# An FSMN and ternary feed-forward layer on one core: start-up work moved between engines, clearing and filter-weight loads spread

### What is the reference?

```python
xn = (x - mean(x)) / sqrt(var(x) + 1e-5)                 # over the last axis
# branch 1
p = xn @ W1 + bias1
band[t, d] = sum over the last 40 positions of p[., d] * memory_weights[1:, d]
p2 = band + memory_weights[0] * (total(p) - band_sum(p))
attn = p2 @ W2 + bias2
# branch 2
delta = 0.7 * mean(abs(w))
wt = where(w > delta, 1, where(w < -delta, -1, 0))
ffn = einsum('bsd,od->bso', xn, wt * alpha) + bias
out = x + attn + ffn
```

### What was edited?

Work of the start moves between engines. VectorE, not ScalarE, rounds W1 to fp32r. Chunk 1's Newton steps go from POOL to VectorE, and the ternary weights from VectorE (two instructions) to POOL (three). TensorE transposes chunk 1 ahead of the whole feed-forward product of chunk 0, and the tap products ahead of the ternary transposes; ScalarE takes chunk 1's high halves ahead of the tap copies and of chunk 0's feed-forward result. POOL clears T as 6, 2, 3 pieces and then one after each of the first five feed-forward additions (before: 7, 4, 5). T is loaded in two halves of channels, each as soon as its eight pieces are cleared, by 24 DMAs of half the size instead of 12; the filter waits for each half separately. In the last stage, both additions of output chunk 0 come ahead of VectorE's fifth transpose.

```diff
-            sp.wait_ge(T_zeroed, G // GS)
-            for q in range(Q):
-                for lag, rows in enumerate((L, L, LATE)):
-                    sp.dma_start(T[q * L:q * L + rows, :, lag, q % 2, :],
-                                 bass.AP(tensor=taps_dram, offset=q * G * WROW + lag * L, ap=[[1, rows], [WROW, G], [1, L]])
-                                 ).then_inc(T_loaded, 16)
+            for h in range(KH):
+                sp.wait_ge(T_zeroed, (h + 1) * L // GS)
+                for q in range(Q):
+                    for lag, rows in enumerate((L, L, LATE)):
+                        sp.dma_start(T[q * L:q * L + rows, h * L:(h + 1) * L, lag, q % 2, :],
+                                     bass.AP(tensor=taps_dram, offset=(q * G + h * L) * WROW + lag * L,
+                                             ap=[[1, rows], [WROW, L], [1, L]])).then_inc(T_loaded[h], 16)
             sp.dma_start(W2[:, :, :], W2_in.rearrange("(h p) c -> p h c", p=P)).then_inc(W2_loaded, 16)
             sp.dma_start(perm[:, :], perm_in).then_inc(perm_loaded, 16)
...
-            clear_T(range(0, 7))
+            clear_T(range(0, 6))
             pool.wait_ge(xn_first[1], 2)
-            clear_T(range(7, 11))
-            newton(1)
+            clear_T(range(6, 8))
+            pool.wait_ge(w_loaded, 16)
+            pool.wait_ge(delta_done, 2)
+            nc.gpsimd.tensor_scalar(wneg, w, delta[:, 1:2], None, ALU.is_lt).then_inc(wneg_done, 1)
+            nc.gpsimd.tensor_scalar(tern, w, delta[:, 0:1], None, ALU.is_gt).then_inc(wneg_done, 1)
+            pool.wait_ge(wneg_done, 2)
+            nc.gpsimd.tensor_tensor(tern, tern, wneg, ALU.subtract).then_inc(tern_done, 1)
...
             newton(2)
             pool.wait_ge(xn_first[1], 6)
-            clear_T(range(11, G // GS))
+            clear_T(range(8, 11))
             for k in range(CHUNKS):
                 if k + 3 < CHUNKS:
                     newton(k + 3)
                 for u in range(2):
                     add_ffn(k, u)
+                if 11 + k < G // GS:
+                    clear_T([11 + k])
...
-            act.wait_ge(W1_loaded, 16)
-            nc.scalar.activation(W1h[:, :, :], W1[:, :, :], ACT.Copy).then_inc(W1h_done, 1)
...
             root(turn(1), 1)
+            normalise_first(1, 1)
             act.wait_ge(wT_mm, 1)
             nc.scalar.activation(wT[:, :, :], y_ps[1][:, :].rearrange("p (h o) -> p h o", h=KH),
                                  ACT.Copy).then_inc(wT_done, 1)
-            normalise_first(1, 1)
+            x_high(1, [0])
+            root(turn(2), 0)
+            x_high(1, [1])
...
-            act.wait_ge(small_loaded, 16 * 3)
-            take_ffn(0, [0])
-            x_high(1)
-            take_ffn(0, [1])
-            root(turn(2), 0)
-            normalise_first(2, 0)
...
+            act.wait_ge(small_loaded, 16 * 3)
+            take_ffn(0)
+            normalise_first(2, 0)
...
+            dve.wait_ge(W1_loaded, 16)
+            V.tensor_copy(W1h[:, :, :], W1[:, :, :]).then_inc(W1h_done, 1)
             invert(2, 0, b)
...
-            dve.wait_ge(delta_done, 2)
-            V.tensor_scalar(wneg, w, delta[:, 1:2], None, ALU.is_lt).then_inc(wneg_done, 1)
-            dve.wait_ge(wneg_done, 1)
-            V.scalar_tensor_tensor(tern, w, delta[:, 0:1], wneg, ALU.is_gt, ALU.subtract).then_inc(tern_done, 1)
             invert(turn(1), 1)
+            newton_a(turn(1), 1)
+            newton_b(turn(1), 1)
+            newton_c(turn(1), 1)
+            shifts(turn(1), 1)
+            normalise_rest(1, 1)
+            statistics(2, 0)
             to_filter_layout(0, 0)
-            normalise_rest(1, 1)
+            invert(turn(2), 0)
             to_filter_layout(0, 1)
-            statistics(2, 0)
-            x_low(1, [0])
-            invert(turn(2), 0)
-            x_low(1, [1])
+            x_low(1)
             normalise_rest(2, 0)
...
             for k in range(CHUNKS - 1):
                 finish(k, 0)
+                if k == 0:
+                    finish(k, 1)
                 if k + 4 < CHUNKS:
                     from_filter_layout(1, k + 4)
-                finish(k, 1)
+                if k > 0:
+                    finish(k, 1)
...
+            pe.wait_ge(tern_done, 1)
+            for d in range(KH):
+                for o in range(KH):
+                    last = nc.tensor.transpose(y_ps[1][:, d * D + o * P:d * D + (o + 1) * P], tern[:, o, d * P:(d + 1) * P], ident[:, :])
+            last.then_inc(wT_mm, 1)
+            first_transposes(1, 1)
             pe.wait_ge(wT_done, 1)
-            feed_forward(0, [0])
-            first_transposes(1, 1)
-            feed_forward(0, [1])
+            feed_forward(0)
             project(1)
...
                     if n == SETS // KH * SET:
                         pe.wait_ge(p_done[1], CHUNKS)
+                        pe.wait_ge(T_loaded[1], 16 * Q * LAGS)
...
-            pe.wait_ge(T_loaded, 16 * Q * LAGS)
+            pe.wait_ge(T_loaded[0], 16 * Q * LAGS)
```

More of the change, by code:

```diff
@@ L164, in fsmn_ternary_layer @@
         W1h_done, W1l_done, W2h_done, W2l_done = sem("W1h_done"), sem("W1l_done"), sem("W2h_done"), sem("W2l_done")
-        T_zeroed, T_loaded = sem("T_zeroed"), sem("T_loaded")
+        T_zeroed, T_loaded = sem("T_zeroed"), [sem(f"T_loaded{h}") for h in range(KH)]
         pads_done = sem("pads_done")
@@ L271, in newton @@
                 nc.gpsimd.tensor_tensor(square[j][:, :], rinv[j][:, :], rinv[j][:, :], ALU.mult).then_inc(square_done, 1)
-                pool.wait_ge(moments_done, 2 * k)
-                pool.wait_ge(square_done, k)
+                pool.wait_ge(moments_done, 2 * (k - 1))
+                pool.wait_ge(square_done, k - 1)
                 nc.gpsimd.tensor_tensor(newt[j][:, :], vareps[j][:, :], square[j][:, :], ALU.mult).then_inc(product_done, 1)
-                pool.wait_ge(product_done, k)
+                pool.wait_ge(product_done, k - 1)
                 nc.gpsimd.tensor_scalar(newt2[j][:, :], newt[j][:, :], -0.5, 1.5, ALU.mult, ALU.add).then_inc(factor_done, 1)
-                pool.wait_ge(factor_done, k)
+                pool.wait_ge(factor_done, k - 1)
                 nc.gpsimd.tensor_tensor(rstd[j][:, :], newt2[j][:, :], rinv[j][:, :], ALU.mult).then_inc(rstd_by_pool, 1)
-                pool.wait_ge(rstd_by_pool, k)
+                pool.wait_ge(rstd_by_pool, k - 1)
                 nc.gpsimd.tensor_tensor(shift[j][:, :], negmean[j][:, :], rstd[j][:, :], ALU.mult).then_inc(shift_by_pool, 1)
-            clear_T(range(0, 7))
+            clear_T(range(0, 6))
             pool.wait_ge(xn_first[1], 2)
-            clear_T(range(7, 11))
-            newton(1)
+            clear_T(range(6, 8))
[5 more added lines that the diff above has]
+            nc.gpsimd.tensor_tensor(tern, tern, wneg, ALU.subtract).then_inc(tern_done, 1)
             pool.wait_ge(zeroed, 3)
@@ L329, in normalise_first @@
             def normalise_first(k, j):
-                if k:
-                    act.wait_ge(shift_by_pool, k)
+                if k >= 2:
+                    act.wait_ge(shift_by_pool, k - 1)
                 else:
-                    act.wait_ge(shift_done, 1)
+                    act.wait_ge(shift_done, 2 * k + 1)
                 if k >= 2:
@@ L345, in normalise, with x_high @@
                 last.then_inc(xn_done, 1)
-            def x_high(k):
-                for h in range(KH):
+            def x_high(k, halves=range(KH)):
+                for h in halves:
                     act.wait_ge(xT_mm[h], k + 1)
@@ L516, in normalise_rest @@
             def normalise_rest(k, j):
-                if k:
-                    dve.wait_ge(shift_by_pool, k)
+                if k >= 2:
+                    dve.wait_ge(shift_by_pool, k - 1)
                 else:
-                    dve.wait_ge(shift_done, 2)
+                    dve.wait_ge(shift_done, 2 + k)
                 if k >= 2:
@@ L736, in _ @@
             project(0)
[L737 to L741, removed]
             pe.wait_ge(mw_loaded, 16 * 3)
```

### What does the profiler show before the change?

How to read it: one execution, slowest core, us unless ns; L and a number is a source line. 1 busy time by engine, 2 the same in 40 slices (tenths; PEclk the granted TensorE clock), 3 DMA queues, 4 the chain that set the end, 5 groups by cost and what they waited for, 6 DMA issues and landing times.

```text
span 108.8 us, 3261 instructions
## 1 busy us (share of the span) xinstructions
PE 100.7 (93%) x1304; PEld 92.0 (85%) x1304; DVE 85.8 (79%) x182; ACT 66.3 (61%) x140; POOL 61.4 (56%) x104
## 2 busy tenths in 40 slices
PE   6987999799599999999999999999999997999980
PEld 6965699496398989897979999999999996999980
DVE  0669989699689989791956226999999999998960
ACT  5176179441979797979742324333699599997000
POOL 8917634497968776769783140000166439999300
PEclk9999999999999999999999999999999999999998
DMA  3898711699489889940000000000000002566895
GB/s 66 288 291 219 205 46 30 151 371 316 55 130 180 118 129 137 135 64 0 0 0 6 0 6 6 0 6 6 0 6 6 0 0 95 194 227 230 270 339 197
DMA packets 29054, 12.31 MB, mean 113 GB/s; under 512 B 19270, under 2 KB 29040, under 8 KB 29040
## 3 DMA queue, kind: packets, MB, share of 16 engines
q1 hardware_dynamic: 29040, 12.11, 45.8%
HBM read 7.78 MB, written 4.33 MB: 111 GB/s over the span
## 4 chain that ended last, share of the span: by engine, by line
PE 49%; DVE 29%; POOL 5%; issue 5%; ACT 5%; DMA 4%; SPq 1%; POOLq 0%
DVE p L608 10%; DVE x L622 9%; PE o_ps L706 6%; PE o_ps L707 6%; PE pT_ps L682 4%; PE pT_ps L690 4%; PE pT_ps L683 4%; PE xT_ps L672 4%; DMA W<-in_L_attn_W_dram 4%; POOL T L262 3%; PE xT_ps L776 3%; PE y_ps L776 3%; ACT xn L326 2%; DVE xn L525 1%; PE xT_ps L791 1%
## 5 line engine op out<-in xcount | busy, mean ns | idle before, releaser
L303 POOL TENSOR_TENSOR lo<-p,hi 128x512 fp32r<-128x512 f32 x14 | 18.0, 1300 | 18.5 <-ACT hi L435 18.5
L297 POOL TENSOR_TENSOR x<-x,ffn 128x512 f32<-128x512 f32 x16 | 20.4, 1292 | 6.7 <-ACT ffn L358 6.7
L513 DVE STREAM_TRANSPOSE p<-pT_ps 128x512 f32<-128x512 f32 x16 | 17.1, 1111 | 4.8 <-PE pT_ps L690 4.7
L326 ACT ACTIVATE xn<-x,shift,rstd 128x256 f32<-128x256 f32 x26 | 13.7, 591 | 6.3 <-POOL shift L280 6.3
L608 DVE STREAM_TRANSPOSE p<-T 128x512 f32<-128x512 f32 x16 | 16.9, 1100 | 0.0
L706 PE MATMUL o_ps<-wT,hi 128*128 128x256 f32 x64 | 16.5, 293 | 0.0
L707 PE MATMUL o_ps<-wT,lo 128*128 128x256 f32 x64 | 15.8, 283 | 0.0
L465 DVE BATCH_NORM_STATS2 stats<-x 128x6 f32<-128x256 f32 x32 | 11.2, 405 | 3.6 <-DMA x<-n_L_attn_input_data_dram 3.6
L682 PE MATMUL pT_ps<-hi,W1h 128*128 128x512 f32 x32 | 12.8, 401 | 0.9 <-ACT hi L351 0.8
L262 POOL MEMSET T<- 128x768 f32 x16 | 11.0, 739 | 3.6 <-DVE xn L525 3.6
L358 ACT ACTIVATE ffn<-o_ps,alpha 128x512 f32<-128x512 f32 x16 | 10.4, 681 | 3.8 <-PE o_ps L707 3.8
(11 more groups left out here) (103 smaller groups left out, 210.2 us busy)
## 6 DMA issues: line engine op xcount, KB each, us to landing
out_dram<-x SPq DMA_DIRECT2D x15, 256.0 KB, 2.6
x<-n_L_attn_input_data_dram SPq DMA_DIRECT2D x7, 512.0 KB, 6.4
T<-padded_taps SPq DMA_DIRECT2D x8, 256.0 KB
x<-n_L_attn_input_data_dram SPq DMA_DIRECT2D x2, 256.0 KB, 3.0
W<-in_L_attn_W_dram SPq DMA_DIRECT2D x2, 256.0 KB, 4.5
ffn<-in_L_ffn_weight_dram SPq DMA_DIRECT2D x1, 256.0 KB, 5.0
out_dram<-x SPq DMA_DIRECT2D x2, 128.0 KB, 2.2
T<-padded_taps SPq DMA_DIRECT2D x4, 56.0 KB
```

What stands on the lines that cost most here:

```text
L297: nc.gpsimd.tensor_tensor(at, at, ffn[u][:, :].rearrange("p (t c) -> p t c", t=2), ALU.add).then_inc(ffn_added[u], 1)
L303: nc.gpsimd.tensor_tensor(ylo[h][k % PAIRS][:, :], yT[h][:, k * N:(k + 1) * N], yhi[h][k % PAIRS][:, :].bitcast(f32), ALU.subtract).then_i ...
L326: return nc.scalar.activation(xn[j][:, t, :], x[:, k * CH + t, :], ACT.Identity, bias=shift[j][:, t:t + 1], scale=rstd[j][:, t:t + 1])
L513: V.transpose(dst.rearrange("p r b n -> p (b n) r"), pT_ps[h][:, :].rearrange("p (n i) -> p n i", i=L)[:, :, ::-1]).then_inc(p_done[h], 1)
```

### How fast was the old version?

| | |
|---|---|
| median of three runs | 111.36 us (110.6 to 111.37) |
| profiled execution's own time | 110.64 us |
| its span in the trace | 108.8 us |
| granted TensorE clock, mean | 0.997 |
| busy: TensorE / VectorE / ScalarE / POOL | 93% / 79% / 61% / 56% |
| chain of waits: PE / DVE / POOL / ACT / issue | 49% / 29% / 5% / 5% / 5% |

### Did it help?

Change in run time: -0.86%.

The changed kernel takes 109.9 us (median of 20 executions, 109.01 to 111.07), the kernel before 110.62 us over the 20 executions beside them (110.06 to 111.37): a ratio of 0.9914, with a 95% interval of 0.9889 to 0.9940. It is faster by 0.9%, 0.72 us between the medians; 1.7 us were forecast. The profiled execution took 110.81 us.

What follows compares the result with a forecast made beforehand. TensorE was taken to have no gap from about 30 us to the filter's end, with a VectorE-bound stretch after. Start -1.4, middle +0.3, end -0.6 sum to -1.7 us: 111.36 to 109.7 us, range 108.2 to 111.4.

Steps and rivals of the forecast that it cites:

- Three cleared pieces instead of five give TensorE back its 1.27 us wait for chunk 3: Start, before chunk 3's Newton steps: shorter POOL clearing takes about 1.4 us out of the wait; 1.27 us booked.
- The other moves of the start gain 0.2 us: Start: chunk 1's transposes come about a microsecond sooner, but VectorE's work keeps its length; 0.2 us allowed.
- W2 lands near 63 us, TensorE may stall, VectorE loses only 0.3 us: Middle: W2 queues behind T's second half; TensorE may stall about a microsecond, VectorE waits for the permutation; +0.3 us.
- The earlier addition at the end gives back 0.6 us: End: output chunk 0's second addition comes one transpose earlier, ending TensorE's 0.64 us wait; -0.6 us.
- The rival, half-size loads of T as slow as whole ones: Middle: W2 and permutation land some 5 us later, bias additions wait; about 113.5 us; chance of slower 0.13.

### Why the prediction came out at more than twice the measured gain

The change made the kernel faster by 0.9% (ratio 0.9914, interval 0.9889 to 0.9940; 110.62 to 109.9 us), where 111.36 to 109.7 us, 1.7 us less, had been forecast. That the forecast time lies within 0.2 us of the measured one is luck: the kernel before took 111.36 us in its first three executions and 110.62 in the 20 beside the changed kernel, and that difference of 0.74 us makes up for most of the missing gain. The main cause of the gain is the shorter clearing of T by POOL between chunk 2's scaling and chunk 3's Newton steps, worth 1.23 us, with 0.57 us from the order at the end; the main cause of its being so small is that two pieces of work, one put on POOL and one made late there, came to lie where VectorE and TensorE needed it: the ternary weights at the start, and the last feed-forward addition in the middle.

1. *Three cleared pieces instead of five give TensorE back its 1.27 us wait for chunk 3.* Right. From chunk 2's scaling to chunk 3's transposes it took 8.39 us before and 7.16 us after (-1.23); with this part of the change on the old start it took 7.17 us.

2. *The other moves of the start gain 0.2 us* (booked with the 1.27 us as 1.4 together; they add to 1.47). This step failed, in sign too: from W1's rounding to chunk 2's scaling the profile has 15.39 us, 0.86 more than before (14.53). The sum took the ternary work off VectorE as a relief and booked nothing for it on POOL. On POOL it takes three instructions, 4.4 us (1.57 + 1.57 + 1.27), where VectorE needed 1.2 us; TensorE stood 1.15 us for it, with chunk 1's transposes queued behind. After that the granted clock fell to its lower level, 1.2 GHz, for about 3 us, the transposes took 1.79 instead of 1.04 us, and POOL's Newton steps for chunk 2, which stand behind them and the tap copy, began at 20.05 instead of 18.32 us. POOL's third instruction also lay on VectorE's scaling of chunk 1: 1.74 us for two tiles instead of 0.74. With the ternary weights alone put back on VectorE, the stretch was 14.57 us, the clock stayed full in all four executions, and the kernel took 109.08 us (110.65 the kernel before beside it). Two profiles of this start in which the clock held, one with other work keeping TensorE busy through the wait, have 14.72 and 14.86 us: the ternary's place costs 0.2 to 0.3 us by itself, TensorE's wait and VectorE's slow scaling together, and the fallen clock some 0.5 to 1.2 us more (up to 15.92 us in another profile with the fallen clock). The clock fell in 13 of the changed kernel's 20 executions, whose median is 0.57 us above that of the other 7. That TensorE's wait makes it fall is likely and not shown: none of four executions had it with the weights back on VectorE, but one of four did with TensorE kept busy through the wait, and one of four with the start as it was.

3. *W2 lands near 63 us, TensorE may stall, VectorE loses only 0.3 us.* The arrival came out right (63.39 us) by two errors against each other: the second twelve loads took 6.75 us, not 9.4, so W2 was issued at 58.30 and not 59.5, but it took 5.1 us to land, not 3.5. The consequence was wrong. TensorE did not stall: its third set of filter products began at 66.12 us (66.04 before). Nor did VectorE wait for the permutation: the product with it began at 65.81 us (65.73 before). What counted was what stands behind ScalarE's wait: the last feed-forward result, and behind it POOL's last addition, which began at 66.22 us, as VectorE began its bias additions. VectorE's first one took 1.735 us, its followers 0.68; VectorE sets the end of this stage, so 0.97 us were lost from chunk 3's transposes to the last filter eviction (55.73 against 54.76). Two runs show that it is this and not W2 itself: with W2 loaded ahead of T's second half the stretch was 54.79 us and the kernel took 109.34 us, and with W2 as late as ever but ScalarE's wait for it moved behind its evictions of the last feed-forward results and the first filter set it was 54.76 us and the kernel took 109.61 us. How much is lost depends on how far the two overlap: 0.41 and 0.46 us in two other profiles, where POOL's addition began 0.68 and 0.66 us ahead of VectorE's.

4. *The earlier addition at the end gives back 0.6 us.* Right: 0.57 us (22.03 to 21.46), and done alone it made the kernel 0.5% faster (ratio 0.9951, 0.9928 to 0.9973).

5. *The rival, half-size loads of T as slow as whole ones.* It did not come where it counted: of half the size, the first 12 took SyncE 12.21 us and the second 12, ahead of W2, 6.75 us, where 12 whole ones took 18.71. So both halves together cost about what the whole did.

From W1's rounding to VectorE's last addition the sum for the profiled execution is +0.86 - 1.23 + 0.97 - 0.57 = +0.03 us, in which the start and the middle gave back all that the clearing and the end had won; in an execution whose clock held, with half the overlap (the profile with TensorE kept busy), it is +0.19 - 1.23 + 0.41 - 0.57 = -1.20 us. The measured -0.72 us is the difference of medians over such executions. How often each overlap comes was not measured, and no run has both repairs, the ternary weights back on VectorE and W2 out of ScalarE's way, together.

### What carries over to other kernels?

Work moved off the busy engine must be priced on the engine that takes it, by that engine's own rows (here 4.4 us instead of 1.2), and by who stands behind it in a third engine's program order. When a load is made later, follow not only its reader but everything behind the reader's wait; here the harm came two engines further, and putting ScalarE's wait a few instructions later removed it. And cut a trace into stretches between fixed instructions: single profiles here showed 0.5 us parts to a few hundredths, where medians of few executions could not.

### What did the runs show of the hardware?

VectorE and POOL got in each other's way only with some instructions. VectorE's bias addition (two operands in SBUF) that began while POOL added in SBUF took longer by about what was left of POOL's instruction: 1.06 us with 1.18 us left (POOL 66.22 to 67.49, VectorE from 66.31), 0.46 us with 0.59 us left in another kernel (1.140 us, POOL until 66.23, VectorE from 65.64). Even a multiplication of 128x2 values took VectorE 1.17 us: it began at 54.50, under an addition of POOL's that ended at 55.65. The Trainium skill, "SBUF — State Buffer", section "Who interferes with whom", says that VectorE with two SBUF inputs contends with a GpSimd instruction that reads SBUF, as does VectorE scaling or copying by its two-port modes, and that the lock is exclusive. For POOL's additions the trace agrees. For its comparisons it does not: POOL's second one also reads SBUF, and under it (12.21 to 13.78) three of VectorE's four Newton steps with two inputs in SBUF took 0.16 us and one 0.29; in the run with W2 loaded early all four took 0.16 under it, as in the run with the ternary weights on VectorE, where POOL stood idle meanwhile. Chunk 1's scaling, an instruction with one tensor input, shows the same two sides: the tile begun under POOL's comparison took 0.41 us, the tile under its subtraction 1.409, the median being 0.412. Whether the scaling runs in a two-port mode no run shows. VectorE's statistics and its subtraction out of PSUM were not slowed under POOL's additions: four of the one took 1.38 us from 27.48 on and two of the other 1.26 us from 26.29 on, as elsewhere, while POOL added from 26.93 to 29.49.

The clock did not fall each time that TensorE stood: in the run with W2 loaded early, with the same start as the changed kernel, TensorE was busy 0.11 us of the stretch from 14 to 15 us, and the granted clock stayed at 1.00:

```profile
14.00:15.00 1.00, 0.11 (x1) 0.12 (x2) 1.00 (x2) 0.61 (x2) 0.83 (x1) 1.00 0.10 33
15.00:16.00 1.00, 1.00 (x10) 1.00 (x11) 1.00 (x4) 0.42 (x1) 0.00 (x0) 1.00 0.00 0
16.00:17.00 1.00, 1.00 (x10) 0.95 (x9) 0.96 (x7) 0.83 (x3) 0.00 (x0) 1.00 0.00 0
```

From W1's rounding to chunk 2's scaling it took 14.86 us here, and 15.39 and 15.92 us in the two profiles of this start in which the clock fell.
